# First group of a six-layer tower: tokens turned gather by gather, low parts from the banks, weight splits moved, loads reordered

### Which function is being tuned?

```python
x = emb_table[source]
for i in range(n_blocks):                      # 6 layers, D = 256, F = 1024
    heads = jnp.einsum('bld,hkd->blhk', x, Wq[i]).reshape(Bx, L, Dm)
    z1 = heads @ Wo[i].T
    a1 = _layernorm(z1 + x, ln1_w[i], ln1_b[i])
    h = jax.nn.relu(a1 @ ff_w1[i].T + ff_b1[i])
    z2 = h @ ff_w2[i].T + ff_b2[i]
    x = _layernorm(z2 + a1, ln2_w[i], ln2_b[i])
```

### What was edited?

- TensorE turns the first group's tokens as each of its four gathers lands, with turns of a unit matrix into an unused bank between them; more such turns (8 and 20) stand ahead of the mix product of group 0 and of the first turn of a1. There are 46 of them. The first turn of a1 goes to banks 4 and 5.
- For groups 0 and 1 ScalarE writes only the high part of x, in two halves, and VectorE takes the low part from the bank (there is neither a scale nor an offset in layer 0).
- ScalarE makes the high parts of the first layer's w1 and w2 ahead of group 0; VectorE makes both low parts there too. The split of w2 in VectorE's group 0 is gone for layer 0.
- w1 is loaded at the start, w2 after the first group's fourth gather; the row vectors of the last norm go to another semaphore, so GpSimd's first addition no longer waits for them.
- VectorE announces the gathers of groups 2 and 3 inside group 0; the clamping of the indices has one step less; three semaphores are merged into others.

```diff
--- before.py
+++ after.py
@@ -312,7 +312,8 @@
 
 
         cst_ok, waited = sem("cst_ok"), sem("waited")
-        ids_in, gathered = sem("ids_in"), [sem(f"gathered{g}") for g in range(NG)]
+        ids_in, gathered = sem("ids_in"), [sem(f"gathered{g}") for g in range(1, NG)]
+        first_in = [sem(f"first_in{t}") for t in range(GT)]
         vec_in, rows_in, rows_ok, aw_in = sem("vec_in"), sem("rows_in"), sem("rows_ok"), sem("aw_in")
         mix_in, w1_in, w2_in = sem("mix_in"), sem("w1_in"), sem("w2_in")
         mm_done, mix_step, mix_ok = sem("mm_done"), sem("mix_step"), sem("mix_ok")
...
@@ -384,17 +385,17 @@
 
             sp.dma_start(ids[:], d["ids"]).then_inc(ids_in, 16)
             sp.dma_start(mixw[:], d["mixw"][0]).then_inc(mix_in, 16)
+            sp.dma_start(w1r[:], d["w1T"][0]).then_inc(w1_in, 16)
             sp.dma_start(colv[:], d["colv"]).then_inc(vec_in, 16)
+            sp.wait_ge(first_in[GT - 1], 16)
+            sp.dma_start(w2r[:], d["w2T"][0]).then_inc(w2_in, 16)
             sp.wait_ge(gathered[0], 16 * GT)
-            sp.dma_start(w1r[:], d["w1T"][0]).then_inc(w1_in, 16)
-            sp.wait_ge(gathered[1], 16 * GT)
             sp.dma_start(ln1row.rearrange("p a n -> p (a n)"),
                          d["ln1row"].rearrange("a n -> (a n)").partition_broadcast(P)).then_inc(rows_in, 16)
-            sp.dma_start(w2r[:], d["w2T"][0]).then_inc(w2_in, 16)
-
-            sp.wait_ge(gathered[NG - 1], 16 * GT)
+
+            sp.wait_ge(gathered[NG - 2], 16 * GT)
             sp.dma_start(rowv[:].rearrange("p a n -> p (a n)"),
-                         d["rowv"].rearrange("a n -> (a n)").partition_broadcast(P)).then_inc(rows_in, 16)
+                         d["rowv"].rearrange("a n -> (a n)").partition_broadcast(P)).then_inc(aw_in, 16)
             sp.dma_start(wk[:], d["wqkv"][:, 1]).then_inc(aw_in, 16)
             sp.dma_start(wqkT[:], d["wqkT"]).then_inc(aw_in, 16)
             sp.dma_start(bp[:], d["bp"]).then_inc(aw_in, 16)
...
@@ -531,13 +532,13 @@
             pool.affine_select(out=eye2[:], in_=eye2[:], compare_op=ALU.not_equal, fill=1.0, base=0,
                                pattern=[[P, KD], [-1, D]], channel_multiplier=1).then_inc(cst_ok, 1)
 
-            pool.wait_ge(mix_step, 4)
+            pool.wait_ge(mix_step, 3)
             for t in range(NT):
                 pool.indirect_dma_start(out=xn[t // GT][:, t % GT, :], out_offset=None, in_=d["emb"],
                                         in_offset=bass.IndirectOffsetOnAxis(ap=idu[:, t:t + 1], axis=0))\
-                    .then_inc(gathered[t // GT], 16)
-
-            pool.wait_ge(rows_in, 32)
+                    .then_inc(first_in[t] if t < GT else gathered[t // GT - 1], 16)
+
+            pool.wait_ge(rows_in, 16)
             pool.tensor_tensor(ln1row[:, 1, :], ln1row[:, 1, :], ln1row[:, 2, :], ALU.add).then_inc(rows_ok, 1)
             pool.wait_ge(rows_ok, 1)
 
...
@@ -740,11 +742,26 @@
                         mm = pe.transpose(bank[c][:, t * P:(t + 1) * P], xn[g][:, t, c * P:(c + 1) * P], ident[:])
                 mm.then_inc(tx_done, 1)
 
-            def turn_a(n, b):
+            def turn_first():
+
+                for t in range(GT):
+                    pe.wait_ge(first_in[t], 16)
+                    for c in range(KD):
+                        mm = pe.transpose(bank[c][:, t * P:(t + 1) * P], xn[0][:, t, c * P:(c + 1) * P], ident[:])
+                    if t < GT - 1:
+                        idle_turns(6)
+                mm.then_inc(tx_done, 1)
+
+            def idle_turns(n):
+
+                for _ in range(n):
+                    pe.transpose(bank[7][:, 0:P], ident[:], ident[:])
+
+            def turn_a(n, b, base=0):
                 pe.wait_ge(an_ok, n + 1)
                 for c in range(KD):
                     for t in range(GT):
-                        mm = pe.transpose(bank[c][:, t * P:(t + 1) * P], an[b][:, t, c * P:(c + 1) * P], ident[:])
+                        mm = pe.transpose(bank[base + c][:, t * P:(t + 1) * P], an[b][:, t, c * P:(c + 1) * P], ident[:])
                 mm.then_inc(ta_done, 1)
 
             def split_product(dst, parts, first, last, shared=False):
@@ -768,7 +785,7 @@
 
             def mix(n):
 
-                pe.wait_ge(xl_ok, n + 1)
+                pe.wait_ge(xl_ok, n + 3 if not isinstance(n, int) or n > 1 else n * KD + KD)
                 for t in range(GT):
                     ts = slice(t * P, (t + 1) * P)
                     for kc in range(KD):
...
@@ -827,13 +844,14 @@
 
             pe.wait_ge(cst_ok, 6)
             mm_mix(0)
-            turn_x(0, 0)
+            turn_first()
+            idle_turns(8)
             pe.wait_ge(mix_ok, 1)
             mix(0)
-            pe.wait_ge(xt_ok, 1)
+            pe.wait_ge(xt_ok, KD)
             turn_x(1, 1)
-            pe.wait_ge(xt_ok, 2)
-            turn_a(0, 0)
+            idle_turns(20)
+            turn_a(0, 0, 4)
             mix(1)
             for u in range(NG):
                 group(0, u, True, False)
...
@@ -1157,13 +1175,13 @@
                     act.wait_ge(h_evac, n * FC + (c + 1))
                     act.activation(hTh[:, c, :], hTr[:, c, :], ACT.Copy).then_inc(hh_ok, 1)
 
-            def turned(done, n, dsts, l, at, ok):
+            def turned(done, n, dsts, l, at, ok, base=0):
 
                 act.wait_ge(done, n + 1)
                 alone(act)
                 for dst in dsts:
                     for c in range(KD):
-                        ins = act.activation(dst[:, c, :], bank[c][:], ACT.Identity,
+                        ins = act.activation(dst[:, c, :], bank[base + c][:], ACT.Identity,
                                              scale=colv[:, ds(l * COLV + (at + c), 1)],
                                              bias=colv[:, ds(l * COLV + (at + KD + c), 1)])
                 ins.then_inc(ok, 1)
@@ -1178,8 +1196,14 @@
             def turned_x(l, u, n, ahead):
                 turned(tx_done, n + ahead, (xTh, xTr), l if u + ahead < NG else l + 1, FC + 2 * KD, xt_ok)
 
-            def turned_a(l, u, n, ahead):
-                turned(ta_done, n + ahead, (aTh, aTr), l if u + ahead < NG else l + 1, FC, at_evac)
+            def embedded_turned(n):
+
+                act.wait_ge(tx_done, n + 1)
+                for c in range(KD):
+                    act.activation(xTh[:, c, :], bank[c][:], ACT.Copy).then_inc(xt_ok, 1)
+
+            def turned_a(l, u, n, ahead, base=0):
+                turned(ta_done, n + ahead, (aTh, aTr), l if u + ahead < NG else l + 1, FC, at_evac, base)
 
             def root(step, n, i, std):
                 act.wait_ge(step, n * 3 + 2)
...
@@ -1235,11 +1259,15 @@
 
             act.wait_ge(cst_ok, 6)
             act.activation(lnsd[:, 0:1], eps_t[:, 0:1], ACT.Sqrt)
+            act.wait_ge(w1_in, 16)
+            act.activation(w1h[:].rearrange("p a n -> p (a n)"), w1r[:].rearrange("p a n -> p (a n)"), ACT.Copy).then_inc(w1h_ok, 1)
+            embedded_turned(0)
+            root(ln1_step, 0, 0, std1)
+            embedded_turned(1)
+            act.wait_ge(w2_in, 16)
+            act.activation(w2h[:].rearrange("p a n -> p (a n)"), w2r[:].rearrange("p a n -> p (a n)"), ACT.Copy).then_inc(w2h_ok, 1)
             act.wait_ge(vec_in, 16)
-            turned_x(0, 0, 0, 0)
-            root(ln1_step, 0, 0, std1)
-            turned_x(0, 1, 1, 0)
-            turned_a(0, 0, 0, 0)
+            turned_a(0, 0, 0, 0, 4)
             for u in range(NG):
                 group(0, u, True, False)
             with act.Fori(1, NL - 1) as l:
@@ -1470,25 +1498,23 @@
         def _(dve):
 
             dve.wait_ge(ids_in, 16)
-            dve.tensor_copy(idf[:], ids[:]).then_inc(mix_step, 1)
+            dve.tensor_scalar(idf[:], ids[:], float(-V), float(V - 1), ALU.max, ALU.min).then_inc(mix_step, 1)
             dve.wait_ge(mix_step, 1)
             dve.tensor_scalar(neg[:], idf[:], 0.0, float(V), ALU.is_lt, ALU.mult).then_inc(mix_step, 1)
             dve.wait_ge(mix_step, 2)
-            dve.tensor_tensor(idf[:], idf[:], neg[:], ALU.add).then_inc(mix_step, 1)
-            dve.wait_ge(mix_step, 3)
-            dve.tensor_scalar(idu[:], idf[:], 0.0, float(V - 1), ALU.max, ALU.min).then_inc(mix_step, 1)
+            dve.tensor_tensor(idu[:], idf[:], neg[:], ALU.add).then_inc(mix_step, 1)
 
             def embed(g):
-                dve.wait_ge(gathered[g], 16 * GT)
+                dve.wait_ge(gathered[g - 1], 16 * GT)
                 dve.sem_inc(xn_ok, 1)
 
             def mixed(l):
                 dve.wait_ge(mm_done, l + 1)
                 dve.tensor_tensor(mixT.rearrange("p a n -> p (a n)"), bank[2][:], eye2.rearrange("p a n -> p (a n)"),
                                   ALU.add).then_inc(mix_step, 1)
-                dve.wait_ge(mix_step, l * 2 + 5)
+                dve.wait_ge(mix_step, l * 2 + 4)
                 dve.tensor_copy(mixTh[:], mixT).then_inc(mix_step, 1)
-                low(mix_step, l * 2 + 6, mixT, mixTh[:], mixTl[:], mix_ok)
```

(55 more changed lines are left out.)

### Where does the old version spend its time?

One profiled execution on the slowest core, in us unless ns is written; L12 is line 12 of the kernel. 1 busy time (PEld: TensorE's weight loads), 2 busy tenths in 40 slices (PEclk: granted clock), 3 DMA queues, 4 the chain that ended last, 5 costly groups with the idle time before them and its releaser, 6 DMA issues.

```text
span 1414.5 us, 25745 instructions
## 1 busy us (share of the span) xinstructions
PE 1358.1 (96%) x8508; PEld 1236.8 (87%) x8509; DVE 1069.7 (76%) x2023; ACT 737.4 (52%) x1395; POOL 471.2 (33%) x436
## 2 busy tenths in 40 slices
PE   4899999999999999999999799999999999999996
PEld 4799999999999899999888687888888889999996
DVE  3678877887987888888688795778746368787785
ACT  2466556656765765674533384767743233333332
POOL 5623322332242252235248502343404502222222
PEclk9999999999999999999999899999999999999998
DMA  7412321321321322211023332000062587788874
GB/s 202 163 48 72 110 81 48 121 93 46 121 93 46 121 69 70 99 40 53 16 88 131 132 97 79 30 22 30 7 287 103 187 286 244 251 257 254 248 242 101
DMA packets 46982, 169.26 MB, mean 120 GB/s; under 512 B 7088, under 2 KB 27184, under 8 KB 38352
## 3 DMA queue, kind: packets, MB, share of 16 engines
q1 hardware_dynamic: 30624, 117.27, 22.8%
q0 software_dynamic: 16304, 51.28, 12.9%
HBM read 118.96 MB, written 41.17 MB: 113 GB/s over the span
## 4 chain that ended last, share of the span: by engine, by line
PE 89%; DVE 5%; ACT 3%; issue 1%; DMA 1%; POOL 1%; POOLq 0%; DVEq 0%; ACTq 0%
PE bank L753 25%; PE bank L754 24%; PE bank L755 24%; PE bank L934 4%; PE bank L899 2%; PE bank L1054 2%; PE bank L747 1%; PE bank L740 1%; PE bank L905 1%; PE bank L925 1%; ACT hTr L1155 1%; ACT hTh L1158 1%; DVE hTl L1541 1%; PE bank L706 1%; PE bank L1073 1%
## 5 line engine op out<-in xcount | busy, mean ns | idle before, releaser
L1541 DVE TENSOR_TENSOR hTl<-hTr,hTh 128x512 fp32r<-128x512 f32 x192 | 200.6, 1068 | 65.3 <-ACT hTh L1158 65.2
L753 PE MATMUL bank<-w2h,hTh 128*128 128x256 f32 x768 | 222.6, 290 | 6.6 <-DVE w2l L1541 6.0
L548 POOL TENSOR_TENSOR ares<-an,rows_mem 128x1024 f32<-128x1024 f32 x24 | 85.1, 3546 | 400.7 <-DVE an L1509 400.6
L754 PE MATMUL bank<-w2l,hTh 128*128 128x256 f32 x768 | 218.4, 284 | 0.0
L755 PE MATMUL bank<-w2h,hTl 128*128 128x256 f32 x768 | 218.4, 284 | 0.0
L1155 ACT ACTIVATE hTr<-bank,colv 128x512 f32<-128x512 f32 x192 | 131.8, 686 | 124.0 <-PE bank L755 121.8
L753 PEld LDWEIGHTS bank<-w2h,hTh 128*128 128x128 f32 x768 | 148.3, 193 | 7.1 <-DVE w2l L1541 6.2
L753 PE MATMUL bank<-aTh,w1h 128*128 128x512 f32 x384 | 150.1, 391 | 1.0 <-DVE aTl L1541 1.0
L754 PE MATMUL bank<-aTl,w1h 128*128 128x512 f32 x384 | 149.7, 390 | 0.0
L755 PE MATMUL bank<-aTh,w1l 128*128 128x512 f32 x384 | 149.6, 390 | 0.0
L754 PEld LDWEIGHTS bank<-w2l,hTh 128*128 128x128 f32 x768 | 148.5, 193 | 0.1
(11 more groups left out here) (283 smaller groups left out, 3702.0 us busy)
## 6 DMA issues: line engine op xcount, KB each, us to landing
lo<-wg_lo SPq DMA_DIRECT2D x38, 1408.0 KB, 5.7
px<-in_wgu POOLq DMA_DIRECT2D x22, 448.0 KB, 4.8
wg_hi<-ph POOLq DMA_DIRECT2D x22, 448.0 KB, 2.8
wg_lo<-pl POOLq DMA_DIRECT2D x22, 448.0 KB, 4.2
wgh<-wg_hi SPq DMA_DIRECT2D x7, 1408.0 KB, 14.4
w1r<-in_w1T SPq DMA_DIRECT2D x6, 1024.0 KB, 5.0
w2r<-in_w2T SPq DMA_DIRECT2D x6, 1024.0 KB, 4.9
slots_x<-zero POOLq DMA_DIRECT2D x40, 130.0 KB, 4.9
```

Source lines behind the costliest of these rows:

```text
L548: pool.tensor_tensor(ares[b][:], an[b][:], ln1row[:, 0, ds(l * D, D)].unsqueeze(1).to_broadcast([P, GT, D]), ALU.mult)\
L753: pe.matmul(dst, wh, xh, start=first, stop=False, skip_group_check=shared)
L754: pe.matmul(dst, wh, xl, start=False, stop=False, skip_group_check=shared)
L1541: dve.tensor_tensor(part, whole, high_part, ALU.subtract).then_inc(ok, 1)
```

### What were the times without the change?

| | |
|---|---|
| time, median of 3 runs | 1416.31 us (1415.75 to 1417.15) |
| time of the profiled execution | 1416.26 us |
| its span | 1414.5 us |
| TensorE busy | 1358.1 us, 96% |
| VectorE busy | 1069.7 us, 76% |
| ScalarE busy | 737.4 us, 52% |
| GpSimd busy | 471.2 us, 33% |
| TensorE in the chain that ended last | 89% |
| mean granted clock of TensorE | 0.985 |

### Did it help?

The edit saved 0.82% of the run time.

| | before | after |
|---|---|---|
| time, median | 1416.03 us (1415.41 to 1417.15, 4 runs) | 1404.24 us (1402.75 to 1406.67, 4 runs) |
| time of the profiled execution, its span | 1416.26, 1414.5 us | 1406.67, 1405.1 us |
| TensorE busy | 1358.1 us, 96% | 1361.3 us, 97% |
| VectorE busy | 1069.7 us | 1067.4 us |
| mean granted clock | 0.985 | 0.985 |

The ratio is 0.9918, with a 95% interval from 0.9902 to 0.9934: 11.8 us less. The profiled execution is the longest of the four, so its span shows only 9.4 us of that.

The account below looks back on a forecast made before the run. TensorE waits for the first group's operands until 61.4 us, then matmuls bound the chain, so the hand-over's gain is kept: 4.5 (opening) + 5 (w2 wait) + 2.5 (clock) = 12 us, giving 1404.3 us, range 1400.5 to 1409.5.

Parts of the forecast that it names:

- The earlier tokens: Opening: first mix product at about 14.5 us, first widening product at about 30.3 instead of 34.82, a gain of 4.5 us.
- The first narrow product: Group 0's first narrow product: 5 us from the ended wait for w2's low part, 2.5 us from full clock.
- the wait for w2's low part: Ahead of the first narrow product: 5.96 us of waiting go, minus about 1 us for h's low parts; 5 us.
- the clock: Stretch 52.8 to 61.4 us, granted clock 0.66: 8.6 us would be 5.7 at full clock; 2.5 us counted.
- the low parts of h beside GpSimd's additions: Group 0: slowed by those additions, they then set the pace, costing about 1 us of the w2 gain.
- The rest only shifts: Behind the hand-over to group 0: later stages should only shift, with no further change in time.
- The way to a slower end: Opening: w1 and w2 loads delay tokens some 8 us each, unit turns queue, about 1420 us; chance of slower 0.04.

### Why was the prediction right in its total, and which steps of it missed?

**The cause.** The change takes three losses from the handover between the opening and group 0: the first widening product starts 5.6 us earlier (29.21 us instead of 34.82), the 5.96 us of waiting for w2's low part are gone, and the half-clock stretch behind that wait too (8.6 us at a granted clock of 0.66 became 6.0 us at 1.00). From there on the program is bound by matmuls, so it keeps 14.1 us at the start of layer 1 (94.78 us instead of 108.86). The measured end is 11.8 us earlier, 1404.24 against 1416.03. I had forecast 12 us at the handover and no change behind it. The handover paid 14.1 in the trace, and by the medians 2.3 of that were gone at the end: that the total came out so close is luck.

**The earlier tokens.** To the earlier opening I gave 4.5 us: I put the first mix product at 14.5 us, the statistics at 19.6 and the first widening product at 30.3. Measured were 14.79, 19.33 and 29.21. The step was right; the size was off by 1.1 us, since I had made ScalarE's w2 copy (estimated at 2.9 us from copies out of a bank that also apply a scale and an offset) hold back the copies of a1. It took 1.91 us and ended 0.5 us before the turn of a1 did, and with the copy taken out the first widening product started at 29.5 us all the same. Which part of the opening (turns gather by gather, low parts from the banks, the w1 split moved) gives how much of the 5.6 us is separated by no run.

**The first narrow product.** I gave 5 us to the wait for w2's low part, 1 us less than it measured, and 2.5 us to the clock. From the first widening product to the first narrow one it was 17.97 us before and is 11.81 us now: 6.2 us; the clock gave 2.6. But I laid this gain to moving the w2 split ahead of group 0 alone, and priced the low parts of h beside GpSimd's additions at about 1 us. This step failed. With only w2's load and split moved ahead of group 0 in the kernel before, the time stayed the same (1416.81 us, ratio 0.9995, interval 0.9985 to 1.0005): four low parts of h took 11.0 us instead of 2.5, TensorE waited 4.8 us for them and fell to half clock. What the prediction passed over is that the change also lets GpSimd's first addition start without the row vectors of the last norm. With both in it, the kernel before took 1408.72 us, and TensorE waited for nothing in group 0; that release alone was not run in it. In the whole change the release seems to matter less: with it alone undone, the trace shows one wait of 1.58 us, as the earlier tokens had moved VectorE's norm of group 1 ahead of GpSimd's additions. The median is 1405.51 us, but four of its ten runs took 1409.8 to 1414.0 (the changed kernel: 1402.75 to 1406.67, and 1402.71 to 1410.82 when run again), so the release may be worth some 3 us there; why these runs are longer stays open.

**The parts don't add.** At the start of layer 1 the w2 part (w2's load and split moved ahead of group 0) with the release of GpSimd's first addition is worth 8.8 us, and all but the w2 part is worth 8.3 us (108.86 - 100.53; with the w2 split put back into group 0 the changed kernel took 1408.29 us), yet the whole is worth 13.1 to 14.1 us. Both halves hold the release and take from the same wait: with GpSimd's additions ended before it, the w2 split takes 3.5 us instead of 8.3.

**The rest only shifts.** I had the later stages only shift. This step failed too, and by chance its loss offset what the handover gave beyond 12 us. At the entry of the expert layer the changed kernel's first trace was 15.3 us ahead, at the end of the chain of waits 9.7. Busy time of the stretch with the first shared products of the expert layer (stretch; us; busy us and instructions of PE, PEld, DVE, ACT, POOL; granted clock; DMA share; GB/s), in the changed kernel, then in the one with w2's split put back, then in the one with the w2 part alone:

```profile
1012.90:1033.35 20.45, 20.45 (x96) 18.20 (x94) 5.05 (x10) 5.49 (x7) 0.96 (x6) 0.67 0.57 227
```

```profile
1018.90:1036.10 17.20, 17.20 (x95) 15.03 (x93) 5.05 (x10) 5.49 (x7) 0.96 (x6) 0.80 0.51 202
```

```profile
1027.10:1047.60 20.50, 20.50 (x96) 18.28 (x94) 5.05 (x10) 5.49 (x7) 0.96 (x6) 0.67 0.56 223
```

The same work takes 17.2 us at a granted clock of 0.80 or 20.5 us at 0.67; it took 17.2 us in the kernel before. From the same ScalarE copy ahead of it to the same addition of VectorE behind it, eight traces show 69.1 to 69.2 us three times (the kernel before, and the changed one with the w2 split put back or with the release undone), 70.8 once (the changed kernel without its unit turns) and 72.4 to 72.5 four times (the changed kernel twice, and the kernel before with the w2 part alone and with the release added to it). The kernel before (69.2) and that with the w2 part alone (72.5) reach layer 1 within 0.2 us of one another and stand on either side; the changed kernel with the release undone (69.1) and the whole change (72.4) stand on either side too. So the loss doesn't go with the change as a whole. Ahead of the stretch TensorE has short idle pieces, before as after (10.3 us busy of 13.0), and what differs is where the clock's fall and rise land behind them. The Trainium skill, "TensorE: Matmul & The Clock Gate", section "What's actually happening", states that what decides on the clock is free-running and doesn't start anew with a kernel, which would give such a spread from one and the same program. No run here shows that: 17.2 and 20.5 us come from different programs, and both traces of the changed kernel have 20.5. So this last link is argued and not shown. A second loss of 2.4 us, from there to the end, was 0.5 us in the changed kernel's second trace, so that one does vary for one program.

**The way to a slower end** that I named, gathers delayed by the loads beside them, didn't come: the first four gathers landed by 12.2 us (11.8 before) and the second four at 19.2 (19.93 before), with w1 already loaded by 7.7 us.

### What carries over to other kernels?

When two engines slow one another, taking work off one of them pays nothing if the other's work then lands on the next thing that is waited for: look at what the second engine does in that stretch, and at what released it. Here GpSimd's additions hung on a semaphore that also counted a load which they don't read. And when several parts aim at one wait, price them together: moving w2's split alone gave 0, all the rest without it 8 us, all together 14.

### What was not expected of the hardware?

- Two engines in one another's way don't share the loss evenly; one of them carries nearly all of it. A low part of 128x512 takes VectorE 0.69 us; beside GpSimd's additions four took 8.7 to 11.0 us while the additions of 128x1024 took 2.35 to 2.65. In the other pattern four took 2.5 us and the addition 5.60: it ended at 53.75 us, 2.2 us after the last of five VectorE instructions in a row (51.50). The Trainium skill, "SBUF — State Buffer", section "Who interferes with whom", states that an instruction of VectorE with two inputs in SBUF contends with a GpSimd instruction that reads SBUF, and that the order of issue decides who is blocked. The traces agree on the first. The order of the recorded starts doesn't tell the two patterns apart: in one trace (w2's split moved and GpSimd released early, in the kernel before) a low part started at 39.32 us, 0.22 ahead of an addition, and took 3.19 us while the addition took 2.41; another started at 47.88, 0.27 ahead of an addition, and took 0.68 while the addition took 5.60. GpSimd had just issued a transfer in the first case and had been idle for 1.74 us in the second; whether that decides isn't shown.
- Waits of 0.91 and 1.58 us ahead of a narrow product left the granted clock at 1.00; one of 3.03 us was followed by 0.50 from 55 to 60 us (with a further wait of 1.11 us in that stretch), one of 4.07 us by 5 us at 0.66, one of 5.96 us by 8.6 us at 0.66.
- 46 turns of a unit matrix kept the granted clock at 1.00 from 25 to 30 us (0.66 without them), and no gain from them is seen in the end: 1403.74 us without, 1404.24 and 1404.31 with them.
